# Residual adds of the convolution and the channel mix as accumulating transfers

### What does this kernel compute?

```python
def layernorm(x):                      # over the last axis, eps 1e-5, no gain or shift
    return (x - mean(x)) / sqrt(var(x) + 1e-5)

# x: 8 batches x 1024 tokens x 256 channels, float32
x = x + layernorm(L0_attn(layernorm(x)))   # gated long convolution (the "convolution")
x = x + layernorm(L0_ffn(layernorm(x)))    # channel mix
x = x + layernorm(L1_attn(layernorm(x)))   # linear attention + 3 levels of MLP
x = x + layernorm(L1_ffn(layernorm(x)))    # MLP whose weights are mixed per batch from 8 experts

def L0_attn(u):
    uc = short_conv3(u @ in_w + in_b)          # 768 channels, depthwise, causal
    x0, x1, v = split(uc)
    vx = v * x1
    y = long_conv(vx, k)                       # by FFT; k from a small MLP
    return ((y + vx * filt_bias) * x0) @ out_w + out_b

def L0_ffn(x):
    x_prev = shift_by_one_token(x)
    xr, xk = (m * x + (1 - m) * x_prev for m in (mu_r, mu_k))
    return sigmoid(xr @ W_r.T) * (square(relu(xk @ W_k.T)) @ W_v.T)
```

### What was edited?

GpSimd no longer adds the residual with a `tensor_tensor`. It issues a transfer from memory into z with `accum_op=ALU.add`, so that the transfer itself adds what it reads to what z holds. The loads of the residual on the sync queue go, with their buffers `x_res`, their semaphores, and VectorE's wait before it overwrites x0. The store of z now waits for the transfer's 16 increments; in the channel mix each of the two z has a semaphore of its own for it.

```diff
--- before.py
+++ after.py
@@ -406,7 +406,7 @@
     x = [ph.sb(f"x{b}", [P, TT, D]) for b in range(2)]
     front = TokenNorm(ph, "front")
     ph.room = late
-    x_res, z, r = ([ph.sb(f"{n}{b}", [P, TT, D]) for b in range(2)] for n in ("x_res", "z", "r"))
+    z, r = ([ph.sb(f"{n}{b}", [P, TT, D]) for b in range(2)] for n in ("z", "r"))
     xT = [ph.sb(f"xT{b}", [P, DH, BLK + 1]) for b in range(2)]
     dx, kr, ka = ([ph.sb(f"{n}{b}", [P, DH, BLK]) for b in range(2)] for n in ("dx", "kr", "ka"))
     mixed = {m: [ph.sb(f"mix_{m}{b}", [P, DH, BLK]) for b in range(2)] for m in "rk"}
@@ -416,7 +416,6 @@
     pR = [ph.ps(f"pR{h}", [P, 2, D]) for h in range(2)]
     pV = [ph.ps(f"pV{h}", [P, 2, D]) for h in range(2)]
     x_loaded = [ph.sem(f"x_loaded{b}") for b in range(2)]
-    res_loaded = [ph.sem(f"res_loaded{b}") for b in range(2)]
     stored = [ph.sem(f"stored{b}") for b in range(2)]
     zeroed = ph.sem("zeroed")
     turned = ph.sem("turned")
@@ -430,7 +429,7 @@
     sig_done = ph.sem("r_sig")
     v_done = ph.sem("v_mm")
     z_done = ph.sem("z")
-    added = ph.sem("added")
+    added = [ph.sem(f"added{b}") for b in range(2)]
     w_loaded = ph.sem("w_loaded")
     W_COUNT = 16 * 5
     AHEAD, BEHIND = 4, 2
@@ -449,17 +448,11 @@
             wait(sp, turned, 2 * p + par - 1)
             sp.dma_start(x[par][:, :, :], tokens(x_dram, 2 * p + par)).then_inc(x_loaded[par], 16)
 
-        def load_res(p, par):
-
-            wait(sp, added, 2 * p + par - 1)
-            sp.dma_start(x_res[par][:, :, :], tokens(x_dram, 2 * p + par)).then_inc(res_loaded[par], 16)
-
         def store(p, par):
-            sp.wait_ge(added, 2 * p + par + 1)
+            sp.wait_ge(added[par], 16 * (p + 1))
             sp.dma_start(tokens(y_dram, 2 * p + par), z[par][:, :, :]).then_inc(stored[par], 16)
 
         def body(do):
-            do(-1, load_res)
             do(4, load)
             do(-2, store)
 
@@ -497,8 +490,7 @@
 
         def add(p, par):
             pool.wait_ge(back.done, 2 * p + par + 1)
-            pool.wait_ge(res_loaded[par], 16 * (p + 1))
-            pool.tensor_tensor(z[par][:, :, :], z[par][:, :, :], x_res[par][:, :, :], ALU.add).then_inc(added, 1)
+            pool.dma_start(z[par][:, :, :], tokens(x_dram, 2 * p + par), accum_op=ALU.add).then_inc(added[par], 16)
 
         def body(do):
             do(1, difference)
@@ -2178,14 +2170,12 @@
     yf = [ph.sb(f"yf{b}", [P, 2, 2, D]) for b in range(2)]
     yv = yp[:, :, :].rearrange("p h (t r) -> p h r t", r=2)
     z = zy[:, :].rearrange("p (t d) -> p t d", d=D)
-    residual = [t[:, :, :].rearrange("p a (b d) -> p (a b) d", d=D) for t in x0]
     front = TokenNorm(ph, "front", 2 * TT)
 
     pE = [ph.ps(f"pE{n}", [P, BLK]) for n in range(2)]
     pF = [ph.ps(f"pF{n}", [P, BLK]) for n in range(2)]
     pG = [ph.ps(f"pG{n}", [P, 2, 2, D]) for n in range(2)]
     x_loaded = ph.sem("x_loaded")
-    res_loaded = [ph.sem(f"res_loaded{b}") for b in range(2)]
     stored = ph.sem("stored")
     turned = ph.sem("turned")
     padded = ph.sem("padded")
@@ -2220,13 +2210,6 @@
         return min(count, most) if isinstance(count, int) else count
 
     def sync(sp):
-        def load_residual(p, par):
-            i = 2 * p + par
-
-            sp.wait_ge(yv_done, 2 * (i + 1))
-            src = x_dram[bass.ds(i * SEQ, SEQ), :].rearrange("(t p) d -> p t d", p=P)
-            sp.dma_start(residual[par], src).then_inc(res_loaded[par], 16)
-
         def load(p, par):
             i = 2 * p + par
             for b in range(2):
@@ -2237,17 +2220,15 @@
 
         def store(p, par):
             i = 2 * p + par
-            sp.wait_ge(added, i + 1)
+            sp.wait_ge(added, 16 * (i + 1))
             dst = y_dram[bass.ds(i * SEQ, SEQ), :].rearrange("(t p) d -> p t d", p=P)
             sp.dma_start(dst, z).then_inc(stored, 16)
 
         def body(do):
-            do(-1, load_residual)
             do(2, load)
             do(-1, store)
 
         Steps(sp, BATCH, AHEAD, BEHIND, body).rest(2)
-        load_residual(*LAST)
         yield
         store(*LAST)
         yield
@@ -2271,9 +2252,10 @@
             return stage
 
         def add(p, par):
-            pool.wait_ge(back.done, 2 * p + par + 1)
-            pool.wait_ge(res_loaded[par], 16 * (p + 1))
-            pool.tensor_tensor(z, z, residual[par], ALU.add).then_inc(added, 1)
+            i = 2 * p + par
+            pool.wait_ge(back.done, i + 1)
+            src = x_dram[bass.ds(i * SEQ, SEQ), :].rearrange("(t p) d -> p t d", p=P)
+            pool.dma_start(z, src, accum_op=ALU.add).then_inc(added, 16)
 
         def body(do):
             do(0, sums(0))
@@ -2389,9 +2371,6 @@
                 if n == 0:
 
                     wait(dve, fold_done, 4 * i)
-                if kind == "x0":
-
-                    wait(dve, added, i - 1)
                 dve.wait_ge(t0_done, 6 * i + n + 1)
                 dve.scalar_tensor_tensor(acc[:, :], u[:, 1:SEQ + 1], sw[:, 1, m:m + 1], acc[:, :],
                                          ALU.mult, ALU.add).then_inc(cv, 1)
```

### What did one profiled run look like?

The page is one execution under the profiler, slowest core; times in us unless marked ns, Lnnn a source line. Parts: engine busy times, 40 slices in busy tenths (PEclk is TensorE's granted clock), DMA queues, the critical chain, the costliest instruction groups (busy, mean ns, idle before and its releaser), DMA issues.

```text
span 3120.8 us, 43156 instructions
## 1 busy us (share of the span) xinstructions
PE 2795.7 (90%) x16148; PEld 2121.5 (68%) x16148; DVE 1797.0 (58%) x3401; ACT 1425.6 (46%) x2322; POOL 800.5 (26%) x615
## 2 busy tenths in 40 slices
PE   2588888886994999993999999999999999999998
PEld 1245555544773777783887878777877787777897
DVE  3588988884863666664343435353535352555665
ACT  1233333332652443433555555555555555544554
POOL 0045565564883111111010101010101010111122
PEclk9799999998996999996999999999999999999999
DMA  1111111002431111103010104241324033569441
GB/s 46 37 32 48 43 41 40 27 27 73 143 121 64 35 41 40 40 28 134 1 41 14 41 14 155 95 162 34 136 96 165 29 127 107 180 220 302 133 136 55
DMA packets 167085, 257.82 MB, mean 83 GB/s; under 512 B 12083, under 2 KB 135941, under 8 KB 157712
## 3 DMA queue, kind: packets, MB, share of 16 engines
q1 hardware_dynamic: 166928, 255.73, 24.7%
HBM read 188.59 MB, written 67.11 MB: 82 GB/s over the span
## 4 chain that ended last, share of the span: by engine, by line
PE 49%; DMA 1%; DVE 1%; ACT 1%; issue 0%; SPq 0%; POOL 0%; POOLq 0%; ACTq 0%
PE t_pg L89 7%; PE t_pg L91 7%; PE t_pg L90 7%; PE t_pH L89 4%; PE t_pH L91 4%; PE t_pH L90 4%; PE t_pH L1243 4%; PE t_pH L1245 4%; PE t_pH L1244 4%; PE t_pT L1862 2%; PE t_pT L1895 2%; DMA t_base<-base_rows_dram 1%; PE t_pT L1854 0%; PE t_pT L268 0%; PE t_pT L1879 0%
## 5 line engine op out<-in xcount | busy, mean ns | idle before, releaser
L1220 DVE TENSOR_TENSOR t_gp_lo<-t_gp_lo_whole,t_gp_hi 128x512 fp32r<-128x512 f32 x512 | 413.6, 809 | 738.8 <-ACT t_gp_hi L1215 737.1
L1210 ACT ACTIVATE t_gp_lo_whole<-t_pg,t_b 128x512 f32<-128x512 f32 x384 | 262.8, 684 | 430.4 <-PE t_pg L91 424.4
L89 PE MATMUL t_pg<-t_hp_hi,t_w_lo 128*128 128x512 f32 x1024 | 409.7, 400 | 0.0
L90 PE MATMUL t_pg<-t_hp_lo,t_w_hi 128*128 128x512 f32 x1024 | 406.1, 397 | 0.0
L91 PE MATMUL t_pg<-t_hp_hi,t_w_hi 128*128 128x512 f32 x1024 | 406.0, 396 | 0.0
L1215 ACT ACTIVATE t_gp_hi<-t_gp_lo_whole 128x512 fp32r<-128x512 f32 x512 | 324.1, 633 | 16.3
L1243 PE MATMUL t_pH<-t_w_hi,t_gp_lo 128*128 128x256 f32 x1024 | 291.7, 285 | 0.0
L1245 PE MATMUL t_pH<-t_w_hi,t_gp_hi 128*128 128x256 f32 x1024 | 288.1, 281 | 0.0
L1244 PE MATMUL t_pH<-t_w_lo,t_gp_hi 128*128 128x256 f32 x1024 | 287.7, 281 | 0.0
L89 PEld LDWEIGHTS t_pg<-t_hp_hi,t_w_lo 128*128 128x128 f32 x1024 | 193.3, 189 | 50.6 <-ACT t_gp_lo_whole L1210 8.4
L91 PEld LDWEIGHTS t_pg<-t_hp_hi,t_w_hi 128*128 128x128 f32 x1024 | 193.3, 189 | 47.6
(11 more groups left out here) (269 smaller groups left out, 5459.7 us busy)
## 6 DMA issues: line engine op xcount, KB each, us to landing
t_tw<-expert_rows_dram SPq DMA_DIRECT2D x64, 1024.0 KB, 7.3
t_xres<-x_after SPq DMA_DIRECT2D x32, 512.0 KB, 5.4
t_base<-base_rows_dram SPq DMA_DIRECT2D x64, 256.0 KB, 7.5
batch_weights<-t_mw SPq DMA_DIRECT2D x64, 256.0 KB, 2.3
t_raw<-batch_weights SPq DMA_DIRECT2D x128, 128.0 KB, 5.9
hy_x<-u_dram SPq DMA_DIRECT2D x16, 512.0 KB, 4.0
hy_x<-u_dram SPq DMA_DIRECT2D x8, 1024.0 KB, 5.8
x_after<-hy_zy SPq DMA_DIRECT2D x8, 1024.0 KB, 4.3
```

The costliest lines, as they stand in the source:

```text
L89: pe.matmul(out, w_lo, x_hi, start=start, stop=False)
L90: pe.matmul(out, w_hi, x_lo, start=False, stop=False)
L1210: act.activation(self.g[s], self.pg[s][:, :], ACT.Gelu_apprx_tanh, bias=bias).then_inc(self.g_done, 1)
L1220: dve.tensor_tensor(self.gp[s][1][:, :], self.g[s], self.gp[s][0][:, :].bitcast(F32), ALU.subtract).then_inc(self.lo_done, 1)
```

### What were the times without the change?

| what | value |
|---|---|
| median of three runs | 3125.96 us (3123.36 to 3129.58) |
| profiled execution, its own time | 3122.54 us |
| its span | 3120.8 us |
| granted TensorE clock, mean | 0.958 |
| busy over the span: TensorE, VectorE, ScalarE, GpSimd | 90%, 58%, 46%, 26% |
| GpSimd's adds: convolution (L2276), channel mix (L501) | 8 of 5.49 us median, 16 of 2.36 us |
| TensorE's transposes L2538 waiting for ScalarE's hy_up, 235 to 735 us | 31.7 us in 6 waits |
| transfers on GpSimd's queue | none |

### Faster or slower?

The kernel now needs 0.57% less time.

| | before | after |
|---|---|---|
| median, us | 3126.49 (3123.36 to 3129.58, 4 runs) | 3110.06 (3102.65 to 3111.53, 4 runs) |
| ratio, with its 95% interval | 1 | 0.9943 [0.9924, 0.9962] |
| profiled execution, own time / span, us | 3122.54 / 3120.8 | 3111.53 / 3109.9 |
| granted TensorE clock, mean | 0.958 | 0.957 |
| busy: TensorE, VectorE, ScalarE, GpSimd, us | 2795.7, 1797.0, 1425.6, 800.5 | 2804.3, 1775.2, 1424.9, 754.8 |

The kernel is 0.6% faster, some 16 us. The timeline of the convolution after the change answers to the earlier trace rows: start, us, engine, instruction, idle before. The "tap" is VectorE's `SCALAR_TENSOR_TENSOR` of the short convolution.

A forecast was written before the change was run, and what follows sets the result against it. No engine was taken as full in the convolution, where GpSimd's add delays VectorE's path; TensorE bounds the channel mix. 3126 - 29 + 5 = 3102 us, put at 3104 for a possible partial loss; range 3086 to 3134 us.

The forecast's parts named there:

- The main cause: Convolution: GpSimd's add lies across VectorE's path, its tap takes 5.41 instead of 1.28 us, costing about 4.1 us per batch.
- The issue of the transfer is short and harmless for VectorE: GpSimd, in the add's place: the transfer's issue was taken as short and no hindrance for VectorE; no row priced it.
- The rival: Channel mix: 5 us issue instead of 2.36 us add, 19 us lost, convolution's gain half lost, about 3136 us; slower: 0.17.
- 4.1 us in each of seven batches, 29 us: Convolution: removing the add saves 4.1 us of critical path per batch, seven batches, -29 us.
- Nothing to gain in the channel mix: Channel mix: TensorE is busy 80.00 of 80 us, so 2.4 us less on GpSimd buys nothing.
- A longer end of the channel mix, 3 to 4 us: Channel mix's end: a 512 KB accumulating transfer of 5 to 6 us replaces the last add of 2.34 us, +3 to +4 us.
- 1 us for the convolution's last store: Convolution's end: the last store comes later by as much as the channel mix's, mostly hidden, +1 us.

### Why the prediction held, and which of its terms were off

**The main cause, as forecast.** The kernel got 16 us faster, 3126.49 to 3110.06, because GpSimd's residual add no longer stops VectorE in the convolution. The add, 128x2048, ran once per batch, 5.49 us in six of the eight. The convolution tap that VectorE started in its shadow took 5.41 us in place of 1.28, and the multiplication, the folding, ScalarE's copy and TensorE's transposes hung on it. With the transfer instead, the tap takes 1.28 us and TensorE's wait falls from 6.07 to 1.94 us. Four timed kernels hold this up: the convolution's part of the change alone took 3107.39 us, where the kernel before took 3124.53 beside it; the channel mix's part alone took 3134.39; the full change with a GpSimd add of the same length on data that nobody needs took 3127.76, so the gain was gone; and with three memsets of about the same total length in its place it took 3105.87. So do the traces: from the first residual add or transfer of the convolution to its last it was 485.4 us in the kernel before and 486.1 with only the channel mix changed, 468.7, 468.6 and 468.8 us in the full change, with the convolution's part alone and with the memsets, and 488.1 with the extra add. The Trainium skill, page "SBUF — State Buffer", section "Who interferes with whom", states the rule: a VectorE instruction with two inputs in on-chip memory contends with a GpSimd instruction that reads it, and not with one that only writes it. The runs agree on both halves: the tap, which has two inputs in on-chip memory, took 6.21 us beside the extra add of 5.15 us, and 1.28 us beside the memsets.

**The issue of the transfer is short and harmless for VectorE: right.** It is 1.59 us for the 1 MB of a batch and 1.33 us for the 512 KB of a block, and the tap beside it keeps its 1.28 us. The transfer of a batch landed 9.7 us after its issue, where 6 to 9 had been put, and in the convolution VectorE was never listed as waiting for z because of it. The rival, an issue of 5 us that would fill GpSimd in the channel mix, did not come about: GpSimd's busy time in the steady channel mix fell from 70.02 of 80 us to 58.19 of 75.

**4.1 us in each of seven batches, 29 us: the mechanism right, the size too large.** This is the term that was mis-sized: from its first add to its last the convolution became 16.7 us shorter. Two things had been passed over.

The first is TensorE's pace behind the wait. In each of the first five periods the transposes ended 4.1 us sooner after the add or transfer than before, just as forecast. What was lost was lost in the eight matmuls behind them. The fifth period, before (its add starts at 587.02 us) and after (its transfer is issued at 577.86):

```profile
596.76 4.01 PE L2538 MATMUL hy_pE<-c_ident,hy_fold 128*128 128x128 f32 x16 [5.92 <-ACT hy_up L2315]
601.53 3.70 PE L2552 MATMUL hy_pF<-hy_vT,hy_grid 128*128 128x512 f32 x8 [0.76 <-ACT hy_vT L2338]
```
```profile
583.49 1.23 PE L2517 MATMUL hy_pE<-c_ident,hy_fold 128*128 128x128 f32 x8 [1.79 <-ACT hy_up L2297]
585.52 1.97 PE L2517 MATMUL hy_pE<-c_ident,hy_fold 128*128 128x128 f32 x8 [0.81 <-ACT hy_vT L2320]
588.25 5.65 PE L2531 MATMUL hy_pF<-hy_vT,hy_grid 128*128 128x512 f32 x8 [0.76 <-ACT hy_vT L2320]
```

The transposes end 13.75 us behind the add before and 9.63 us behind the transfer after, 4.12 us sooner; the new wait of 0.8 us between their halves is already counted in this and costs nothing of it. Then the eight matmuls take 5.65 instead of 3.70 us, and the period is 2.3 us shorter. The granted clock of the same stretches, before and after (stretch in us, its length, busy us of TensorE, its weight loads, VectorE, ScalarE and GpSimd, then the granted clock of TensorE):

```profile
596.76:600.76 4.00, 3.93 (x16) 3.13 (x16) 2.96 (x5) 3.18 (x6) 0.00 (x0) 0.50 0.00 0
601.53:605.06 3.53, 3.53 (x9) 1.57 (x9) 3.50 (x3) 0.00 (x0) 0.00 (x0) 1.00 0.30 71
```
```profile
585.52:587.50 1.98, 1.97 (x8) 1.57 (x8) 1.98 (x4) 1.04 (x2) 0.00 (x0) 0.50 0.78 123
588.25:593.74 5.49, 5.49 (x8) 2.37 (x9) 4.14 (x4) 1.24 (x1) 0.00 (x0) 0.64 0.54 193
```

Before, TensorE idled 5.92 us, in which the clock fell (0.68 from 593.8 to 594.8 us), then made all 16 transposes at the lower level, 1.2 GHz (0.50), and was back at 2.4 GHz for the matmuls. After, it idled 1.79 us and made the first eight transposes at full clock; the clock fell behind them, and the eight matmuls were partly at the lower level. In the five periods these eight took 5.37, 3.69, 5.71, 5.27 and 3.70 us before and 5.81, 5.67, 5.67, 5.61 and 5.65 us after. The 4.1 us less what the eight took longer make 3.7, 2.1, 4.2, 3.8 and 2.2 us; the periods fell by 3.7, 2.1, 4.2, 3.8 and 2.3. The full change, the convolution's part alone and the kernel with three memsets agree in this (5.65, 5.63 and 5.63 us in the fifth period).

The second is the number of batches. VectorE's tap was lengthened in six periods, not seven. In the sixth the transposes had waited only 1.99 us for it, and the period fell by 1.5 us. The seventh has no such tap and became 0.9 us longer: TensorE waited 2.1 us less for z (5.01 to 2.87), but two groups of its matmuls took 5.29 and 10.13 us instead of 3.72 and 8.84. One period had been multiplied by seven (and taken for 72 us long, where the four full ones were 73.8 to 76.0); the list of TensorE's waits, 31.7 us in 6 of them, was at hand and has room for at most six.

**Nothing to gain in the channel mix, because TensorE is full: right.** It is 75.00 of 75 us busy there after the change too. A new wait came up, VectorE for the store of z, since the transfer takes 7.0 us from issue to landing where the add took 2.36; it came to 12.6 us in 6 waits but is almost hidden under TensorE's work. The sixteen gates, first to last, take 158.35 us instead of 159.25.

**A longer end of the channel mix, 3 to 4 us, and 1 us for the convolution's last store: near in the first, not seen in the second.** From the start of the last add, now the issue of the last transfer, to the next stage's first load it is 11.38 instead of 6.99 us, 4.4 us more; the transfer of 512 KB took 7.0 us, where 5 to 6 had been put. The convolution's end did not get longer: its last add, 4.54 us from 771.50, had stood ahead of a subtraction of the channel mix on GpSimd (775.98 us), and without it the channel mix's first gate follows 2.8 us sooner.

**The sum: 3104 us forecast, 3110.06 measured, inside a range of 48 us.** Two errors partly cancelled, which was luck: the two profiled executions show 16.7 us less in the convolution and 0.4 us more from there to the next stage, where the forecast's terms had -29 and +5. The two spans differ by only 10.9 us, since the profiled execution after the change lost another 4.7 us ahead of the first changed instruction. Of these, 3.4 us are lost in two groups of eight matmuls of the convolution. The first of them, before and after:

```profile
160.80 3.70 PE L2552 MATMUL hy_pF<-hy_vT,hy_grid 128*128 128x512 f32 x8 [0.69 <-ACT hy_vT L2338]
```
```profile
162.05 5.43 PE L2531 MATMUL hy_pF<-hy_vT,hy_grid 128*128 128x512 f32 x8 [0.69 <-ACT hy_vT L2320]
```

The second took 3.70 and 5.40 us. The granted clock was 1.00 in both groups before and 0.67 after. No work that runs in that stretch differs. With the convolution's part alone both groups took 3.70 us as well; in all four kernels whose channel mix was changed they took 5.37 to 5.43 us. The first add or transfer came at 286.1 us before and at 285.4 with the convolution's part alone, and at 290.8, 291.1, 289.4 and 289.9 us in those four. So the 3.4 us went with the changed program in every trace taken, one per kernel; why stays open. That the timed medians differ by 16.4 us, as the changed stretches alone would have it, therefore proves little.

The two parts of the change do not add up either. Against the kernel before, the convolution's part alone took 17.1 us less and the channel mix's part alone 9.9 us more, but both together, timed at another time with the kernel before, 16.4 us less. From the convolution's last add or transfer to the next stage's first load it was 186.8 us before, 188.9 and 191.7 with one part alone, and 187.2 with both. The runs do not show what makes the difference.

### What carries over to other kernels?

Look not only at what an engine off the path takes, but at what runs beside it: GpSimd's two-input adds on on-chip memory lengthened VectorE's two-input operations by nearly their own length (by 4.9 us beside 5.15), its memsets did not, and the same line with two very different durations in one trace (1.28 and 5.4 us) is the sign. An accumulating transfer takes such an add away for 1.3 to 1.6 us of GpSimd, but it brings its result about 4.4 us later, so it pays where there is slack behind it, and costs where a stage ends with it. Before a saving of one period is multiplied, count the periods in which the wait really stands, and look at the granted clock of TensorE behind the wait: a shorter wait gave back 4.1 us here, and matmuls that now ran at the lower level took up to 2.0 of them again.

### What did the runs show of the hardware?

- A GpSimd memset of 128x2048 float32 does not slow VectorE's two-input operations (1.28 and 1.23 us beside it); beside a tensor_tensor of the same shape, 5.15 us long, the tap of 1.28 us took 6.21.
- An accumulating transfer from memory into on-chip memory, in runs of 1 KB, landed 9.7 us after its issue for 1 MB and 7.0 us for 512 KB, where the plain loads of the residual that they replace took 5.8 and 5.6 us in the kernel before.
- In the fifth batch's period, after a wait of 5.92 us TensorE made 16 transposes at a granted clock of 0.50 and the eight matmuls behind them at 1.00 (3.70 us). After a wait of 1.79 us, with the transfer, the clock fell later, and the same eight matmuls had 0.64 (5.65 us).
- The same two groups of eight matmuls, ahead of every changed instruction, had a granted clock of 1.00 (3.70 us each) in the kernel before and 0.67 (5.43 and 5.40 us) after the change.
